# One kernel, five moves: a scatter in groups of four on two semaphores, late turns ahead of the last routed product, and the last chunk's down products tile by tile

### What does this kernel compute?

```python
x = _layernorm(x + attention(x))          # sparse top-8 plus local window, 16 heads
scores = sigmoid(x @ gate_w.T)            # 16 experts in 4 groups
# the best 2 groups, of them the best 4 experts; weights w are normalised
h = silu(x @ w1[e]) * (x @ w3[e]);  y = sum over the 4 picks of w * (h @ w2[e])
z = silu(x @ sw1) * (x @ sw3) @ sw2       # shared expert, inner width 704
out = _layernorm(x + y + z)
```

### Which lines change?

- **Scatter.** POOL used one semaphore per pick and waited after every eighth DMA until all eight had landed. Now groups of four DMAs take two semaphores by turns; before a group is issued, the group two before it must have landed. Both are waited for at the end of a pick.
- **Pieces 6 and 7.** DVE made their low parts right before the router; now it makes them within it, behind `place` and ahead of the wait for the counts.
- **Waits by column block.** The first `up` of a chunk waited for all four split column blocks; now it waits for each as it comes to it (in `front` and late).
- **The late transition.** The four turns of the first late chunk stood behind the last routed `down`; now three stand ahead of it, in banks that are then free (`late_bank`), and the fourth behind it. ACT splits the first three ahead of storing tile 75. DVE splits ahead of adding the early chunk.
- **The last late chunk.** Its six `up` blocks run one after the other, each hidden block in a place of its own (`late_hidden`); then the down products run tile by tile, all six blocks for one tile before the next.
- **Tables.** Sums, statistics and means of tiles stand behind other blocks, and the last four tiles' means each follow their own statistics.

```diff
@@ -978,11 +978,14 @@
     for n in range(NT):
+        group = (k * NT + n) // SCAT
+        if n % SCAT == 0:
+            wait_for(pool, s_scat[group % 2], 16 * SCAT * (group // 2))
         pool.indirect_dma_start(xs[:, :], bass.IndirectOffsetOnAxis(ap=slots[:, n, k:k + 1], axis=0),
                                 acc[:, n, :], None, bounds_check=MAXT * P - 1,
-                                oob_is_err=False).then_inc(s_scat[k], 16)
-        if n % DRAIN == DRAIN - 1:
-            pool.wait_ge(s_scat[k], 16 * (n + 1))
+                                oob_is_err=False).then_inc(s_scat[group % 2], 16)
+    for half in s_scat:
+        pool.wait_ge(half, 16 * NT // 2 * (k + 1))
     pool.nop().then_inc(s_ready, 1)
@@ -1098,7 +1101,8 @@
                     load_piece(i)
-                sp.wait_ge(s_scat[0], 16 * NT)
+                for half in s_scat:
+                    sp.wait_ge(half, 16 * NT // 2)
                 sp.dma_start(x[:, :], xs[P:2 * P, :]).then_inc(x_in, 16)
@@ -1153,6 +1155,8 @@
                         for k in range(KC):
+                            if q == 0 and w == 0:
+                                pe.wait_ge(s_xlo, c * KC + k + 1)
                             at = w13_cols(w, k)[0] + b * P
@@ -1344,8 +1348,6 @@
                     x_low(0, k)
-                piece_low(2 * QUARTERS - 2)
-                piece_low(2 * QUARTERS - 1)
                 dve.wait_ge(s_sig, 1)
@@ -1388,6 +1390,8 @@
                 then(dve.tensor_tensor(place, place, picked, ALU.mult))
+                piece_low(2 * QUARTERS - 2)
+                piece_low(2 * QUARTERS - 1)
@@ -1456,11 +1460,11 @@
     NG = 6
-    SUMS = {1: (0,), 2: (1,), 3: (2, 3), 4: (4,), 5: (5,), 6: (6, 7), 7: (8,), 8: (9,), 9: (10,), 10: (11,), 12: (12,),
-            13: (13,), 14: (14,), 15: (15,)}
...
+    SUMS = {1: (0,), 2: (1,), 3: (2,), 4: (3, 4), 5: (5,), 6: (6,), 7: (7,), 8: (8,), 9: (9,), 10: (10,), 11: (11, 12),
+            14: (13,), 17: (14, 15)}
...
@@ -1502,6 +1506,18 @@
+        def late_bank(i):
+
+            return b_u1 if i == 0 else b_u3 if i in (1, 3) else bank[i % 2]
+
+        def late_hidden(m):
+
+            q = m - (LCH - 1) * NB
+            if q < 0:
+                return chhi[:, m % 2, :], chlo[:, m % 2, :]
+            area = (wlo[:, 2, 2 * KC * CH // 2:], wlo[:, 2, :], whi[:, 3, :])[q // 2]
+            return area[:, q % 2 * 2 * CH:][:, 0:CH], area[:, q % 2 * 2 * CH:][:, CH:2 * CH]
+
         def first_of(eng, e):
@@ -1622,16 +1638,15 @@
                 end = first_of(pe, E)
-                turn_hidden(end)
-                down(end)
...
                     i = c * KC + k
-                    if i == 0:
+                    if i == 2:
                         pe.wait_ge(s_xlo, end)
-                    wait_for(pe, c_xlo, i - 1)
+                    if i > 2:
+                        pe.wait_ge(c_xlo, i - 1)
                     for j in range(TPC):
-                        mm = pe.transpose(bank[i % 2][:, j * P:(j + 1) * P], acc[:, LATE + c * TPC + j, k * P:(k + 1) * P],
+                        mm = pe.transpose(late_bank(i)[:, j * P:(j + 1) * P], acc[:, LATE + c * TPC + j, k * P:(k + 1) * P],
                                           ident[:, :])
@@ -1648,6 +1661,8 @@
                         for k in range(KC):
+                            if q == 0 and w == 0:
+                                pe.wait_ge(c_xlo, c * KC + k + 1)
                             at = w13_cols(w, k)[0] + b * P
@@ -1675,21 +1690,41 @@
-                for k in range(KC):
+                def late_down_by_tile(c):
+                    for i in range(TPC):
+                        pe.wait_ge(c_added, (c - 1) * TPC + i + 1)
+                        for q in range(NB):
+                            b = q % HB
+                            rows = hb_rows(b)
+                            lo_, hi_ = w2_cols(b)
+                            if i == 0:
+                                pe.wait_ge(c_hlo, c * NB + q + 1)
+                            high, low = (h[0:rows, i * P:(i + 1) * P] for h in late_hidden(c * NB + q))
+                            mm = three_products(pe, b_y[i][:, :], (high, low),
+                                                (whi[0:rows, slot(q // HB), lo_:hi_], wlo[0:rows, slot(q // HB), lo_:hi_]),
+                                                q == 0, q == NB - 1)
+                        mm.then_inc(c_y, 1)
+
+                turn_hidden(end)
+                for k in range(KC - 1):
                     late_turn(0, k)
-                for c in range(LCH):
+                down(end)
+                late_turn(0, KC - 1)
+                for c in range(LCH - 1):
                     late_up(c, 0)
...
                         late_up(c, q)
-                        more = q == NB - 1 and c + 1 < LCH
-                        if more:
+                        if q == NB - 1:
                             late_turn(c + 1, 0)
...
                         late_down(c, q - 1)
-                        if more:
+                        if q == NB - 1:
                             late_turn(c + 1, 2)
...
                     late_down(c, NB - 1)
+                for q in range(NB):
+                    late_up(LCH - 1, q)
+                late_down_by_tile(LCH - 1)
@@ -1731,21 +1766,22 @@
                 h_high(end)
-                y_store(end)
...
                     wait_for(act, c_u3, c * NB)
-                    act.copy(cxhi[:, k, :], bank[i % 2][:, :]).then_inc(c_xhi, 1)
+                    act.copy(cxhi[:, k, :], late_bank(i)[:, :]).then_inc(c_xhi, 1)
...
-                for k in range(KC):
+                for k in range(KC - 1):
                     late_x_high(0, k)
+                y_store(end)
+                late_x_high(0, KC - 1)
                 for m in range(LCH * NB):
@@ -1757,11 +1793,16 @@
                     act.wait_ge(c_hid, m + 1)
-                    if q == 1:
+                    if c == LCH - 1:
+                        if q == 2:
+                            act.wait_ge(c_y, c * TPC)
+                        if q == 4:
+                            act.wait_ge(s_sum, PICK * (2 * NG + 1))
+                    elif q == 1:
                         wait_for(act, c_y, c * TPC)
...
                         wait_for(act, c_dn, c * (NB - 1) + max(q - 1, 0))
-                    act.copy(chhi[0:rows, m % 2, :], chid[0:rows, :]).then_inc(c_hhi, 1)
+                    act.copy(late_hidden(m)[0][0:rows, :], chid[0:rows, :]).then_inc(c_hhi, 1)
                     if more:
@@ -1865,12 +1907,12 @@
+                for k in range(KC):
+                    late_x_low(0, k)
                 dve.wait_ge(s_ready, PICK)
...
                                       ALU.add).then_inc(s_early, 1)
-                for k in range(KC):
-                    late_x_low(0, k)
                 for m in range(LCH * NB):
@@ -1882,7 +1924,6 @@
                     moments(n)
-                for n in range(NT - TPC, NT):
                     less_mean(n)
...
```

19 lines of the change are left out of this document (8 added, 11 removed).

### What does the profiler show before the change?

One profiled execution on the slowest core, in us unless ns is written; L12 is line 12 of the kernel. 1 busy time (PEld: TensorE's weight loads), 2 busy tenths in 40 slices (PEclk: granted clock), 3 DMA queues, 4 the chain that ended last, 5 costly groups with the idle time before them and its releaser, 6 DMA issues. The chain is left out here.

```text
span 2233.8 us, 43528 instructions
## 1 busy us (share of the span) xinstructions
PE 2139.4 (96%) x13185; PEld 1955.5 (88%) x13186; DVE 1451.7 (65%) x4594; ACT 1190.8 (53%) x3951; POOL 1355.1 (61%) x1942
## 2 busy tenths in 40 slices
PE   5899999999999999999999999797999999899997
PEld 3799999999999999999999999476999999798775
DVE  5688888888888888888888888573222222222665
ACT  2567667667667767767667767532333333232222
POOL 2687767667667667667767767236732047874750
PEclk9999999999999999999999999898999999999998
DMA  5600440000000000000000000236743246663541
GB/s 153 212 22 20 148 160 20 4 22 21 3 23 20 4 22 21 4 23 20 4 22 20 4 1 2 84 115 231 247 156 115 80 131 199 187 192 116 167 146 38
DMA packets 88027, 177.51 MB, mean 79 GB/s; under 512 B 11616, under 2 KB 40992, under 8 KB 87712
## 3 DMA queue, kind: packets, MB, share of 16 engines
q1 hardware_dynamic: 54224, 100.92, 14.6%
q10 hardware_dynamic: 23328, 40.73, 5.6%
q0 software_dynamic: 10288, 33.58, 4.6%
HBM read 108.06 MB, written 67.13 MB: 78 GB/s over the span
## 5 line engine op out<-in xcount | busy, mean ns | idle before, releaser
L962 PE MATMUL bank<-whi,xT_lo 128*128 128x384 f32 x1024 | 367.0, 358 | 4.3 <-PEq L181 3.2
L964 PE MATMUL bank<-whi,xT_hi 128*128 128x384 f32 x1024 | 345.6, 337 | 0.0
L963 PE MATMUL bank<-wlo,xT_hi 128*128 128x384 f32 x1024 | 345.4, 337 | 0.0
L811 POOL TENSOR_TENSOR cross<-nat,rope_tables 128x128 f32<-128x128 f32 x256 | 111.5, 436 | 364.3 <-DVE nat L660 364.2
L737 ACT COPY probT<-bank 128x128 f32<-128x128 f32 (+3 forms) x256 | 109.2, 426 | 303.3 <-PE bank L572 303.1
L1783 DVE TENSOR_TENSOR shlo<-bank,shhi 128x256 fp32r<-128x256 f32 x76 | 32.3, 425 | 289.4 <-ACT shhi L1712 289.4
L962 PE MATMUL bank<-ring_hi,xslo 128*128 128x352 f32 x600 | 202.0, 337 | 12.0 <-issue 10.6
L673 DVE SCALAR_TENSOR_TENSOR prob<-taken,prob 128x32 f32<-128x32 f32 (+15 forms) x256 | 206.1, 805 | 0.9 <-ACT prob L748 0.8
L962 PEld LDWEIGHTS bank<-whi,xT_lo 128*128 128x128 f32 x1024 | 193.6, 189 | 5.0 <-issue 3.5
L964 PE MATMUL bank<-ring_hi,xshi 128*128 128x352 f32 x600 | 195.5, 326 | 0.0
L963 PE MATMUL bank<-ring_lo,xshi 128*128 128x352 f32 x600 | 195.1, 325 | 0.0
(11 more groups left out here) (278 smaller groups left out, 6382.3 us busy)
## 6 DMA issues: line engine op xcount, KB each, us to landing
staged<-in_wexp SPq DMA_DIRECT2D x80, 544.0 KB, 4.0
slots_in<-zeros SPq DMA_DIRECT2D x41, 512.0 KB, 6.5
xslot<-slots_in ACTq DMA_DIRECT2D x76, 256.0 KB, 2.7
slots_out<-yslot ACTq DMA_DIRECT2D x76, 256.0 KB, 2.2
wraw<-in_wh SPq DMA_DIRECT2D x16, 768.0 KB, 4.3
slots_out<-zeros SPq DMA_DIRECT2D x9, 512.0 KB, 6.5
acc<-in_x SPq DMA_DIRECT2D x4, 1024.0 KB, 12.1
wo<-in_Wo SPq DMA_DIRECT2D x16, 256.0 KB, 2.6
```

What stands on the lines that cost most here:

```text
L811: pool.tensor_tensor(cross[:, :, :], nat[:, a.two, :, 0:2 * ROT], sin, ALU.mult).then_inc(s_mult, 1)
L962: pe.matmul(out, wl_, xh_, start=first, stop=False)
L963: pe.matmul(out, wh_, xl_, start=False, stop=False)
L964: return pe.matmul(out, wh_, xh_, start=False, stop=last)
```

### What were the times without the change?

| what | value |
|---|---|
| three runs | 2230.13, 2233.13 and 2235.83 us, median 2233.13 |
| the profiled execution | 2235.65 us, of it 2233.8 us from the first to the last instruction (the span) |
| TensorE clock granted, mean | 0.983 of full speed |
| PE, DVE, ACT, POOL busy | 96%, 65%, 53%, 61% of the span |
| attention, up to the start of `front` | about 1425 us |
| `front`, up to the barrier | about 98 us |
| the routed loop | about 523 us |
| from the last routed product to the end | about 187 us |

### Faster or slower?

Change in run time: -0.53%.

The changed kernel took 2220.49 us (median of five runs, 2217.38 to 2221.93) beside 2230.16 for the kernel before (its median of five, the three runs known ahead among them): a ratio of 0.9947, 95% interval 0.9932 to 0.9961. Run again beside other kernels it gave 2219.21 and 0.9938 (0.9924 to 0.9951). So it is faster by some 12 to 14 us, and 4.0 us above the predicted 2216.5.

A forecast was written before the change was run, and what follows sets the result against it. PE, busy for 96% of the span, was taken to bound the kernel; 2.3 + 7.3 + 3.9 + 3.1 = 16.6 us off the profiled 2235.65 gave 2219.0, so 2216.5 us for the median, range 2211.5 to 2224.

The forecast's parts named there:

- term 1: From router to first routed tile: shorter scatter and earlier barrier, 2.3 us gained (ends 0.5 and 5.4).
- Term 2: From the loop to the late chunks: earlier first late block, 7.3 us after leaving 1.5 for low clock (ends 4.4, 8.8).
- Term 3: Second late chunk: PE's 2.26 us wait for a hidden product and low clock go, 3.9 us (ends 2.3, 4.0).
- Term 4: The end: only one token tile stands after PE's last product, 3.1 us gained (ends 2.4 and 3.4).
- The prediction's own sign of being wrong: Forecast wrong if the barrier is not earlier, late stages show more low clock, or the close grows.
- What the head gains, ACT's queue takes back: Front part: slots done 1.5 us earlier, but the first scatter issued at 1490.8, when it was before.
- The eight sums before the first add: Last chunk: sums for tiles 14 and 15 (6.1 us) hold DVE's first add some 4 us.
- The pieces hold nobody: Front part: pieces 10 and 11 land before ACT needs them, term 1 is 5.4, time 2213.4 us; chance 0.10.
- The scatter is no shorter: Scatter: landings, not the drain, set its pace; term 1 is 0, time 2218.8 us; chance 0.05.
- ports: Scatter: every issue takes 2.10 us beside DVE, barrier 8.3 later than before, time 2227.1 us; chance 0.06.
- DVE bounds the last chunk: Last chunk: DVE's sums and adds slower than PE, terms 3 and 4 mostly lost, 2221.9 us; chance 0.08.
- POOL's queue of powers and gathers: Late chunks: powers behind block 7 delay gathers, then DVE and PE; slower by 0.3% needs 33 us delay; chance 0.03.

The follow-up runs named there:

- e5: The kernel before with only the waits by column block in the front part; 2228.02 us, ratio 0.9978 to before.
- e11: The kernel before with the new scatter alone; 2227.69 us, ratio 0.9977 to before.
- e1: The changed kernel with pieces 6 and 7 back at the router's head; 2211.19 us, ratio 0.9906 to before.
- e4: The changed kernel with ACT making the high parts of pieces 10 and 11 behind block 2, not block 1; 2211.63 us, ratio 0.9905 to before.
- e3: The changed kernel with the old scatter and the old place of pieces 6 and 7; 2215.79 us, ratio 0.9925 to before.
- e8: e4 with SP's loads of expert 2 held until the second routed tile has landed; 2211.03 us, ratio 0.9904 to before.
- e7: The kernel before with only the tables of the first two late chunks changed; 2228.88 us, ratio 0.9984 to before.
- e6: The kernel before with the late transition and the waits by column block, last chunk and tables as before; 2225.60 us, ratio 0.9970 to before.
- e2: The changed kernel with the old scatter, pieces 6 and 7 staying moved; 2218.93 us, ratio 0.9940 to before.
- e9: e4 with the last four tiles' powers taken from POOL (root on ACT, reciprocal on DVE); 2210.40 us, ratio 0.9897 to before.

### Why was the prediction right, and where it was not?

**Right in kind, term 1 wrong.** The time lies in the range; terms 2 to 4 came by the mechanisms given. Term 1, 2.3 us, is the step that failed: in the profile the front part gained 1.3 and the loop lost 1.9 (again: 1.4 and 0.9), so -0.7 and +0.5. The prediction's own sign of being wrong, a barrier that is not earlier, all but came: 0.26 us earlier, where 2.5 was forecast.

*What held in it.* The loads of pieces 10 and 11 landed at 1481.7 and 1484.2 (forecast 1481.8 and 1484.5), `silu` of block 2 came at 1485.20 (1485.5), sixteen issues took 20.8 us (21.7), POOL was through at some 1517, and DVE was the last at the barrier.

*What failed.* "What the head gains, ACT's queue takes back": it takes back more. The head gains 3 us, not 1.5, as e5 shows: the low clock at 1460 goes with the wait. (In e11, where the wait stood and the clock stayed up, DVE's last piece ended 1.05 earlier than before; in e5, without the wait, 3.2.) PE therefore comes to the missing `silu` earlier and stands for 4.4 us, not 3.1; and the low clock that I had only in the low end of the range came, in both profiles: twelve products in 5.07 us of PE, 0.42 each against 0.23. DVE's end went to 1522.5, not 1520.1. The other half is in the loop, which I had moving along unchanged. Of the first profile's 1.9 most stands at the third tile, whose turn came 9.2 behind the second's, where it was 7.3 before; in the repeat of the same kernel it was 7.4. e1 has 9.2 too, e4, with the same scatter, 7.6, and the six kernels with the old scatter 7.3 to 7.6. So the delay was seen with the new scatter alone, but not each time; the loop is longer in e1 than in e3 (1.4) and in e11 than before (0.7), and the changed kernel's own two differ by 1.1. That undrained scatters of the second pick crowd the tiles' loads would fit; no run separates it from the loads of pieces, and e8, which moved those, moved the wait with them. The cause of this half stays open.

**Term 2 (7.3).** 8.5 against the profile of before, 6.1 against the same code in e5 and e11. The first late block starts 5.5 behind the last `turn_hidden`, as forecast; the stretch of low clock that I left in did not come in any profile with the edit. **Term 3 (3.9).** 3.0 for the wait and 1.0 behind it against the profile of before, so 4.1 in e7; 2.5 where no low clock followed the wait. **Term 4 (3.1).** 3.4: the last power 2.0 behind PE's end, in every kernel with the new last chunk and that power on POOL. No run parts the order of the products from the order of the means that came with it. The eight sums before the first add cost nothing that could be seen.

**Why the sum was 4 us low.** 1.5 is the sum itself, 16.6 against 15.1. That it is no more is luck in part: term 1 was put 3.0 too high, and terms 2 to 4, 14.3 in the sum, came to 15.9 against the profile of before. The other 2.5 is the step from the profiled execution to the median. Before's stood 2.5 above the median of three runs (5.5 above that of the five, 2.7 to 3.1 above those of the later rounds), and I let the changed kernel stand as far above its own; it stood on it. The late stage of before's execution took 4 us longer than the same code in e5 and e11, by low clock behind waits that the change removes. Terms 2 and 3 counted that as gain, and the 2.5 took off what was partly the same thing. That before's median runs lacked those stretches fits, but no profile of one shows it, and e7's execution had the first of them again. Without them terms 2 to 4 are 6.1 + 2.5 + 3.4 = 12.0, and with term 1 near nothing that is the measured ratio, 0.9947 to 0.9938. One sum of the prediction does not come out: all ends of highest gain (5.4, 8.8, 4.0, 3.4) give 2211.5, not 2213; its range begins at 2211.5 all the same.

**The rivals.** "The pieces hold nobody" did not come, but e4 makes it so: its first turn comes 7.8 earlier than before's, and 6.3 are left when the loop has taken its 1.5, more than the rival's 5.4. "The scatter is no shorter" and "ports" are out by 20.8 us: the 64 issues were these (ns, min/median/max), against 2097 for the longest in the earlier trace rows:

```profile
L984 POOL DMA_INDIRECT slots_in<-acc,slots x64: 967/972/1592, 1489.9 to 1619.1; - x64
```

The rule of the Trainium skill on the shared ports ("SBUF — State Buffer", "SBUF: two separate sides") was taken wider in the prediction than that section has it: there a two-input instruction of VectorE shuts out only a GpSimd instruction that reads SBUF, and the missing descriptors are told of VectorE's two-port modes. Taken to its end it would have made each issue beside such a subtraction long, and the trace does not bear that out: the longest of the sixteen, 1.59 us, lay beside subtractions of a piece, but the issue at 1504.78 took 0.97 with 0.92 us of two-input subtractions beside it. What made the few long ones long no run shows. "DVE bounds the last chunk" and POOL's queue of powers and gathers are out as well: in the late stage PE waits once, the 1.17 us ahead of the last routed `down`.

### What carries over to other kernels?

Before a step is moved to where its engine is idle, follow who waits for its result through every queue: here two subtractions that cost DVE nothing held a load, the load held ACT, ACT held PE, and one change in ACT's order gave all of it back. Where several engines meet at a barrier, shortening one is worth only the distance to the next, so the order of ends belongs in the working. And a stretch of low clock in a single profile is not a fixed cost of the wait ahead of it: price the wait by itself and the clock as a chance; and where the terms already count such a stretch as gain, do not also take off the whole distance between that profile and the median.

### What did the runs show of the hardware?

- The same wait is not always followed by a low clock: 1.40 us ahead of the first late block by 0.50 in the kernel before and in e7, by 1.00 in e5 and e11; 2.26 us in block 6 by 0.57 before and, 2.25 long, by 1.00 in e6; 1.54 us at the head of `front` by 0.66 before and 1.00 in e11. The wait of 4.1 to 4.4 us was followed by it each of three times (both profiles of the changed kernel and e2).
- The start of `front` lay between 1422.88 and 1428.67 us with the same code ahead of it, more than several edits are worth.
- POOL's drain at the close took 9819, 9821 and 9821 ns in the kernel before, the changed one and e9, wherever it began (2223.8, 2208.6, 2183.0), so it can lie beside other engines' work.
